# The rescaled input row produced a step ahead, its wait moved to the first lift, and the first group's high part moved from ScalarE to VectorE

## The diff under test

POOL now makes the upward row of step t + 1 in its turn t, once the state of step t is there. The downward rows are made when they were. On DVE the wait for the row moves from the first reduce to the first lift, which is the instruction that reads the row. The high part of group 0 leaves ACT and becomes a DVE instruction between the first lift and the second reduce; ACT keeps groups 1 and 2 and takes the wait for the shift at group 1.

```diff
                 if t < DOWN:
                     normalise(t)
-                else:
-                    rescale(t)
+                if DOWN <= t + 1 < STEPS:
+                    rescale(t + 1)
...
-                if g == 0 and t % 2:
+                if g == 1 and t % 2:
                     act.wait_ge(shift_ready, segment(t))
...
-                if t + 1 < STEPS:
-                    split_high(t + 1, 0)
...
+            def high_part(t, g):
+
+                dve.wait_ge(state_ready, count(t, g))
+                if t % 2:
+                    dve.wait_ge(shift_ready, segment(t))
+                dve.tensor_scalar(high(t, g), scaled_state(t, g), shift(t), None, ALU.mult).then_inc(high_ready[g], 1)
+
...
             def add_terms(t, g):
 
                 dve.wait_ge(acc_ready, count(t, g))
+                dve.tensor_reduce(total[:, blocks(g), :], by_term(t % 2, g), AXIS.X, ALU.add).then_inc(total_ready, 1)
+
+            def lift(t, g):
+
+                dve.wait_ge(total_ready, count(t, g))
                 if g == 0:
                     dve.wait_ge(added_ready, t + 1)
-                dve.tensor_reduce(total[:, blocks(g), :], by_term(t % 2, g), AXIS.X, ALU.add).then_inc(total_ready, 1)
...
                 add_terms(t, 0)
                 lift(t, 0)
+                high_part(t + 1, 0)
                 add_terms(t, 1)
                 low_part(t + 1, 0)
                 lift(t, 1)
```

## The computation

```python
# x: (4, 1024, 48, 48), W: centre tap (1024, 1024), v = group_norm(x)
def step(carry, row):
    new = relu(einsum('oc,ncw->now', W, carry) + b[None, :, None]) + row
    return new, new
xs = moveaxis(v, 2, 0)
_, ys = scan(step, xs[0], xs[1:])
down = concatenate([xs[:1], ys])
_, ys2 = scan(step, down[-1], down[:-1], reverse=True)
out = x + moveaxis(concatenate([ys2, down[-1:]]), 0, 2)
```

## Baseline

| | us or share |
|---|---|
| median of the runs | 380.39 |
| the profiled execution, its time | 381.43 |
| span of its slowest core (core 0) | 379.6 |
| PE busy / DVE busy / ACT busy / POOL busy | 89% / 69% / 53% / 41% |
| PE waiting for DVE's low parts, 60 to 378 us | 5.9 in 25 waits |
| DVE's reduce waiting for POOL's row, 60 to 378 us: upward, downward | 13.8, 17.7 |
| one pair of steps (odd and even), upward; downward | 6.93; 6.72 |
| PE's fixed work of one even step, 62 matmuls from "ready 0" to the step's end, upward | 1.57 (253.38 to 254.95) |
| odd upward step: PE passes "ready 0", reduce, lift, high part (ACT), second reduce, low part start at | 250.07, 250.27, 250.61, 250.88, 251.02, 251.26 |
| the same step: low part lasts, next step's first matmul | 0.29, 251.66 |
| DVE: reduce of group 1 to the next instruction's start; low part to the next one's start | 0.24; 0.21 |

### One profiled run, no edit

How to read it: one execution, slowest core, us unless ns; L and a number is a source line. 1 busy time by engine, 2 the same in 40 slices (tenths; PEclk the granted TensorE clock), 3 DMA queues, 4 the chain that set the end, 5 groups by cost and what they waited for, 6 DMA issues and landing times.

```text
span 379.6 us, 27172 instructions; the slowest of 8 cores (376.2 to 379.6 us)
## 1 busy us (share of the span) xinstructions
PE 336.1 (89%) x12196; PEld 325.1 (86%) x12196; DVE 260.7 (69%) x1027; ACT 199.6 (53%) x547; POOL 156.6 (41%) x383
## 2 busy tenths in 40 slices
PE   0034599999999999999999999999999999999996
PEld 0023379999999999999999999999999999999996
DVE  2668876666667666666666776777777677777776
ACT  2069815556555555555555545555555555455552
POOL 2049545454454544545555423323322333233231
PEclk9999999999999999999999999999999999999999
DMA  7999700000000000000000000000000000010001
GB/s 195 332 342 318 251 3 6 0 1 0 0 0 2 1 0 0 1 0 0 2 1 0 10 31 32 21 32 31 28 26 31 31 23 31 31 32 21 31 31 34
DMA packets 10104, 18.60 MB, mean 49 GB/s; under 512 B 1248, under 2 KB 7776, under 8 KB 9696
## 3 DMA queue, kind: packets, MB, share of 16 engines
q1 hardware_dynamic: 9936, 18.35, 15.0%
q10 hardware_dynamic: 144, 0.00, 0.0%
HBM read 13.64 MB, written 4.72 MB: 48 GB/s over the span
## 4 chain that ended last, share of the span: by engine, by line
PE 64%; DVE 11%; DMA 8%; POOL 5%; issue 5%; SPq 3%; ACT 3%; DVEq 0%; POOLq 0%
PE bank L796 61%; DMA far<-x_far 8%; DVE total L691 4%; DVE parts L668 3%; POOL added L460 3%; DVE risen L696 3%; ACT parts L558 2%; PE bank L765 2%; SPq L314 2%; POOL scales L364 1%; SPq L308 1%; DVE powers L682 1%; POOL shifts L366 1%; SPq L311 1%; POOL added L452 0%
## 5 line engine op out<-in xcount | busy, mean ns | idle before, releaser
L796 PE MATMUL bank<-parts,w_lo 128*128 128x48 f16 x6016 | 282.0, 183 | 6.0 <-DVE parts L668 5.9
L796 PE MATMUL bank<-parts,w_hi 128*128 128x48 f16 x6016 | 277.8, 183 | 0.2 <-issue 0.2
L796 PEld LDWEIGHTS bank<-parts,w_lo 128*128 128x128 f16 x6016 | 210.6, 96 | 11.0 <-DVE parts L668 8.6
L796 PEld LDWEIGHTS bank<-parts,w_hi 128*128 128x128 f16 x6016 | 211.1, 96 | 0.3 <-issue 0.3
L691 DVE TENSOR_REDUCE total<-bank 128x72 f32<-128x144 f32 (+1 forms) x282 | 81.8, 290 | 73.1 <-PE bank L796 36.5
L515 ACT ACTIVATE bank<-seeds,scales 128x432 f32<-128x432 f32 x94 | 57.7, 614 | 14.4 <-POOL scales L364 14.4
L460 POOL TENSOR_SCALAR added<-rows,scales 128x192 f32<-128x192 f32 x47 | 27.5, 585 | 59.1 <-DVEq L727 57.5
L558 ACT ACTIVATE parts<-risen,shifts 128x72 f16<-128x72 f32 (+1 forms) x69 | 24.0, 348 | 36.8 <-DVE risen L696 35.5
L558 ACT ACTIVATE parts<-rows,shifts 128x72 f16<-128x72 f32 (+1 forms) x72 | 25.1, 348 | 34.1 <-DVE rows L696 32.1
L558 ACT ACTIVATE parts<-risen,unscale 128x72 f16<-128x72 f32 (+1 forms) x69 | 24.0, 348 | 31.6 <-DVE risen L696 31.6
L558 ACT ACTIVATE parts<-rows,unscale 128x72 f16<-128x72 f32 (+1 forms) x69 | 24.0, 348 | 30.6 <-DVE rows L696 30.6
(11 more groups left out here) (120 smaller groups left out, 223.3 us busy)
## 6 DMA issues: line engine op xcount, KB each, us to landing
x<-x_own SPq DMA_DIRECT2D x3, 1536.0 KB, 21.2
out<-x SPq DMA_DIRECT2D x48, 96.0 KB, 1.6
w_raw<-w_t SPq DMA_DIRECT2D x8, 512.0 KB, 10.6
far<-x_far SPq DMA_DIRECT2D x7, 576.0 KB, 30.1
far<-x_far SPq DMA_DIRECT2D x3, 192.0 KB, 19.6
bias_sb<-bias ACTq DMA_DIRECT2D x1, 4.0 KB, 5.7
```

The lines of the kernel that those rows point to most:

```text
L796: done = pe.matmul(acc(t, o), weights(w, o, k), moving(t, k), start=False, stop=(kg == GROUPS - 1 and w is w_hi and k == K - 1 and o == BO ...
```

## Timing with the edit

Run time went down by 2.7%.

The kernel takes 370.29 us (median of four runs, 369.96 to 370.52) against 380.51 for the kernel before in the same comparison: a ratio of 0.9728, with a 95% interval of 0.9712 to 0.9745. The prediction was 370.7, between 367.5 and 375. The profiled execution of after took 370.09 us, and its slowest core, core 1, spans 368.1.

A forecast was written before the change was run, and what follows sets the result against it. The prediction took PE to bound the sweep, stalling only at step starts. Gains of 0.30 us upward and 0.12 downward, by 23 pairs each, gave 6.9 + 2.8 = 9.7 us, so 370.7 us, between 367.5 and 375.

The forecast's parts named there:

- The main cause: Even step's first reduce on DVE: held until 253.98 by POOL's row, where it could start at 253.58, 0.40 earlier.
- The place of the stall: PE stands still only at a step's start: 0.38 us per upward pair, 0.16 downward, none in odd steps.
- The size upward: Upward pairs: 0.38 us of stall less 0.08 gives 0.30 gained, by 23 pairs 6.9 us.
- The size downward: Downward pairs: 0.16 us of stall less 0.04 gives 0.12 gained, by 23 pairs 2.8 us.
- a low part of group 1 that the stall hid: PE's wait for group 1's low part, hidden so far by the long stall: 0.04 us left as a cost.
- The price of the high part on VectorE: Every step on DVE: instruction takes 0.29 us, holds the next 0.21; odd step's low part 0.06 later, just in time.
- the 0.06 us of stall a pair: Start of a step: stall left per pair, as the chain from first group ready takes 1.60 against 1.57 of PE work.
- The sum: Whole sweep: 6.9 us upward and 2.8 downward, together 9.7 us gained, so 370.7 us.
- Its deductions: Costs taken off the gain per pair: text leaves 0.06 and 0.04 us; sums subtract 0.08 upward, 0.04 downward.
- The other side: High part holds DVE 0.45, low part 0.25 late in 92 steps, 23 us lost: 391 us; slower by over 0.2%: 0.04.

## Afterwards

### Why the prediction was right, and which terms were mis-sized

**The main cause.** In the kernel before, VectorE's first reduce of each even step waited for the row that GpSimd prepares, although only the next instruction, the lift, reads that row. With that wait moved to the lift and nothing else changed, the kernel took 369.89 us against 380.94 (ratio 0.9718, 0.9696 to 0.974). The full change took 370.29 us (ratio 0.9728, 0.9712 to 0.9745), and the two ratios can't be told apart. With the wait moved, the reduce could run while GpSimd was still writing: it started 0.20 us after TensorE had the first group ready, where it had been 0.59, and the low part on which TensorE starts its next step came in time.

In an upward pair of the kernel before, VectorE was free from 253.35 us and TensorE had the first group ready at 253.39, but the reduce started at 253.98, 0.10 after the row was written. The Trainium skill's page "TensorE: Matmul & The Clock Gate" (section "Architectural detail: the array is 16× 32×32, not 1× 128×128") says that the queues of ScalarE and VectorE are strict first in, first out. The trace agrees: with the wait one instruction later, the reduce ahead of it ran about 0.4 us sooner.

**The place of the stall.** The prediction held that TensorE stands still at the start of a step, 0.38 us in every upward pair and 0.16 in every downward one, and that the odd steps don't stall there. That held: a pair takes 6.62 us in both directions, in the full change, with the high part back on ScalarE, and with the moved wait alone. It did not hold that TensorE stands still only there. In every even step, before as after, it also waits some 0.05 us in mid-step for the low part of group 1; the last paragraph of this section shows it.

**The size upward.** It foresaw 0.30 us a pair; 0.31 was measured (6.93 to 6.62). It gave this to the reduce being free to start when its accumulator is ready, 0.40 sooner, which was right, but it didn't ask which edit frees it. Upward either one does: with the row made a step ahead alone, upward pairs also took 6.62 us and the kernel 373.08 us.

**The size downward.** It foresaw 0.12 us a pair and 0.10 was measured (6.72 to 6.62). Of the stall of 0.16, 0.04 stays: at this end of a pair TensorE starts 0.04 us late in every kernel that has lost the stall, even with the high part on ScalarE, where the low part was done 0.12 before the next step began (249.49 and 249.61). It is the end of the program's loop over pairs on TensorE; that the loop causes it was not tried. Another 0.02 is lost inside the next step, whose first 60 matmuls take 1.55 us (249.18 to 250.73) where after the long stall they took 1.53 (255.33 to 256.86). The prediction had a term for this, 0.04 for a low part of group 1 that the stall hid; no more than this 0.02 was found.

**The price of the high part on VectorE.** The prediction took 0.29 us for the instruction, 0.21 until the next one, and a low part 0.06 later. It lasted 0.29 and the next one started 0.21 after it, but the low part came only 0.03 to 0.04 later: 1.03 us from reduce to low part in either step, against 1.00 and 0.99 with ScalarE. Alone, in the kernel that still stalls, the move cost 0.02 us a pair and the time didn't change (380.87 us, ratio 0.9993, 0.9978 to 1.0008). From the first group being ready to the next step the prediction counted 1.60 us against 1.57 of TensorE's work. Measured were 1.50 to the end of the low part (247.58 to 249.08) against 1.56 of work (to 249.14), and in the stalled step of the kernel before the next step followed 0.06 after the low part's end (255.27 and 255.33). So the 0.06 us of stall a pair that the prediction left for it wasn't there. An odd step has some 0.02 us to spare: its low part ends at 252.38 and the next step starts at 252.46.

**The sum.** It counted 9.7 us, from 23 pairs in each direction; measured were 10.2 us. Its deductions don't follow from its text, which leaves 0.06 and 0.04 us in a pair, but the sums take off 0.08 upward and 0.04 downward. With 0.10 in both directions its gain would have been 7.8 us and its time 372.6 us. What in fact stayed, 0.04 and 0.02, are in part other things than it named, so the nearness of 370.7 to 370.29 owes something to luck.

On core 0 the stretch from the first setting of the scales to the last went from 315.02 to 304.79 us, 10.23 less. 21 ordinary upward pairs gave 0.31 each, 6.5 us, and 19 downward ones 0.10 each, 1.9 us, together 8.4 where the prediction's figures give 8.6. The rest, 1.8 us, came from pairs that it took for ordinary ones: two single long ones (7.08 to 6.66 and 7.29 to 6.62), the two at the turn (0.51 together), and the first (0.26). The first is not the change's doing alone: on core 4 it was 6.16 in both kernels.

**The other side.** The prediction's way to a loss was a high part that holds VectorE for 0.45 us instead of 0.21, for 391 us. It held it for 0.21.

**What is left.** The matmuls of 48 columns start 0.0252 us apart (58 of them from 247.58 to 249.04 in the kernel after), and 256 of them would be 6.45 of the 6.62 us of a pair. The Trainium skill's page "TensorE: Matmul & The Clock Gate" (section "Wait — 56ns, not 53.3ns?") says that matmuls never start closer than about 25 ns, however few columns they have. The trace agrees, with its 25.2 ns at a granted clock of 0.995 or more. What is above them, 0.17 us a pair or some 8 us in 46 pairs, is the most that a better order around the steps could still save. Two parts of it can be named: the 0.04 at the end of a pair, and 0.05 in the even step, where TensorE turns to group 1 (start us, duration us, engine):

```profile
246.45 0.28 DVE L666 SCALAR_TENSOR_TENSOR parts<-risen,unscale,parts 128x72 f16<-128x72 f32 x1
...
246.52 0.38 PE L802 MATMUL bank<-parts,w_hi 128*128 128x48 f16 x9
...
246.80 0.40 PE L802 MATMUL bank<-parts,w_lo 128*128 128x48 f16 x9
```

Nine matmuls take 0.23 us, but the next ones start 0.28 after them, 0.07 after the low part of group 1 is done (246.73). In the kernel before it was the same: 0.27 (252.34 to 252.61), with the low part done at 252.55, 0.06 earlier, as far ahead as in the stalled step (255.27 and 255.33). No edit here touched this wait.

### What to carry to other kernels

A wait belongs in front of the instruction that reads the data, not in front of the group of instructions it is part of: on an in-order engine everything behind it waits too. Here that one line was worth 2.8%, and once it was moved, making the data earlier or moving work to the engine at hand added nothing that could be measured. When a change bundles several edits, ask of each whether it alone would end the wait that ends last. Two of these three do, the moved wait in full and the earlier row upward only (380.94 to 373.08 us); the third, the high part on VectorE, gains nothing and costs a little that the kernel has slack for.

A stall read as a gap between two instructions should be compared with the same gap where nothing is waited for, since some of it can be the engine's own.

### What was not expected of the hardware

In the kernel before, one downward and one upward pair were 0.36 us longer than the others, the same pairs on the two cores looked at (7.08 against 6.72, and 7.29 against 6.93). On core 0 the downward one is a reduce that starts at 83.86 us, 0.46 after GpSimd's row is written (82.89 + 0.51), where the usual distance is 0.10 (117.36 to 117.46); between 82 and 90 us one packet of an instruction queue was moved. The long downward pair is there again with the row made a step ahead alone (7.08 us). With the wait at the lift it is gone, except for 0.04 us in the full change; with the high part moved alone other single pairs are long (one upward of 7.13 us). What delayed VectorE there was not tried.

GpSimd's small product for the shift took 0.41 us upward and 0.19 downward, in the kernel before and in that after. Upward it runs beside VectorE's 0.41 us addition into the output row (from 246.69 and 246.74 in the kernel with the moved wait alone), downward there is no such addition; that the one slows the other was not tried. In the kernel before it stood on the path, as GpSimd makes the row of an even step right behind it (upward, then downward):

```profile
252.99 0.41 POOL L366 TENSOR_TENSOR shifts<-scales 128x1 f32<-128x1 f32 x1
...
253.38 0.50 POOL L460 TENSOR_SCALAR added<-rows,scales 128x192 f32<-128x192 f32 x1
```

```profile
116.69 0.19 POOL L366 TENSOR_TENSOR shifts<-scales 128x1 f32<-128x1 f32 x1
...
116.85 0.51 POOL L452 TENSOR_TENSOR added<-centred,rstd_scaled 128x192 f32<-128x192 f32 x1
```

The product is 0.22 us longer upward, and the stall was 0.22 longer too, 0.38 against 0.16. The row doesn't read the product's result, so making the row first could have been another way to an earlier row, in both directions; no run did that.
